# Delta rule: TensorE's loop over heads with four heads in a round in place of two

## What was changed

TensorE's loop has 4 rounds of 16 items (four heads) in place of 8 rounds of 8 items (two heads). The work of an item, its order and its waits are the same, and the other engines' programs are untouched.

```diff
@@ -1318,9 +1318,9 @@
             grams(0, 0)
             turn_v(0)
             pair(0, 0, 0)
-            with pe.Fori(0, H // 2) as pair_of_heads:
-                for hb in range(2 * B):
-                    h, b = pair_of_heads * 2 + hb // B, hb % B
+            with pe.Fori(0, H // 4) as four_heads:
+                for hb in range(4 * B):
+                    h, b = four_heads * 4 + hb // B, hb % B
                     n, n1, b1, p, q = h * B + b, h * B + b + 1, (b + 1) % B, b % 2, (b + 1) % 2
                     level_y(0, n, p)
                     pair(1, n, p)
```

## What the kernel has to compute

```python
# B = 2 sequences of T = 512 in the original, here 4 of 512; H = 16 heads, D = 128, HID = 256
q = short_conv(hidden_states @ Wq, conv_q_w)
k = short_conv(hidden_states @ Wk, conv_k_w)
v = short_conv(hidden_states @ Wv, conv_v_w)
g = (hidden_states @ Wfa @ Wfb).reshape(B, T, H, D)
g = -jnp.exp(A_log) * jax.nn.softplus(g + dt_bias.reshape(1, 1, H, D))
beta = jax.nn.sigmoid(hidden_states @ Wb)
q = l2norm(q.reshape(B, T, H, D)) * D ** (-0.5)
k = l2norm(k.reshape(B, T, H, D))

def step(S, inp):                       # scanned over the 512 tokens
    qt, kt, vt, gt, bt = inp
    S = S * jnp.exp(gt)[..., :, None]
    u = (vt - jnp.einsum('bhk,bhkv->bhv', kt, S)) * bt[..., None]
    S = S + kt[..., None] * u[..., None, :]
    ot = jnp.einsum('bhk,bhkv->bhv', qt, S)
    return (S, ot)
...
o = rmsnorm(o, o_norm_w) * jax.nn.sigmoid(go)
o = o.reshape(B, T, H * D) @ Wo
```

## Baseline

| | |
|---|---|
| time, median of 3 | 2655.03 us |
| profiled execution | 2645.11 us, span 2643.1 us |
| mean granted TensorE clock | 0.944 |
| TensorE matmuls busy | 2301.5 us (87%), 38362 instructions |
| TensorE weight loads busy | 1719.4 us (65%) |
| VectorE busy | 1664.2 us (63%) |
| ScalarE busy | 1417.4 us (54%) |
| GpSimd busy | 1168.1 us (44%) |
| DMA queue q8, kind instruction | 333 packets, 5.46 MB, 0.8% of 16 engines' span |

### Its profile

The page is one execution under the profiler, slowest core; times in us unless marked ns, Lnnn a source line. Parts: engine busy times, 40 slices in busy tenths (PEclk is TensorE's granted clock), DMA queues, the critical chain, the costliest instruction groups (busy, mean ns, idle before and its releaser), DMA issues. The chain is left out here.

```text
span 2643.1 us, 96669 instructions
## 1 busy us (share of the span) xinstructions
PE 2301.5 (87%) x38362; PEld 1719.4 (65%) x38362; DVE 1664.2 (63%) x4410; ACT 1417.4 (54%) x3266; POOL 1168.1 (44%) x1478
## 2 busy tenths in 40 slices
PE   4969786699999999998999999899989999996696
PEld 2435464577777767777777777677777777775364
DVE  4673355476767667776777677676767766776512
ACT  1142213466656666665666666666656665664312
POOL 0002002455555556655565555555555655562100
PEclk9979898699999999999999999999999999997798
DMA  1054830000000000000000000000000000000100
GB/s 59 0 180 122 262 84 16 12 11 8 11 5 11 5 11 5 11 13 5 11 5 11 5 11 5 11 5 13 11 5 11 5 12 5 11 5 1 49 1 32
DMA packets 23886, 69.73 MB, mean 26 GB/s; under 512 B 6850, under 2 KB 16291, under 8 KB 19491
## 3 DMA queue, kind: packets, MB, share of 16 engines
q1 hardware_dynamic: 22690, 60.89, 7.6%
q0 software_dynamic: 768, 2.62, 0.3%
HBM read 58.78 MB, written 4.72 MB: 24 GB/s over the span
## 5 line engine op out<-in xcount | busy, mean ns | idle before, releaser
L1827 POOL TENSOR_TENSOR da_kqP<-da_kqP,da_dec 128x512 f32<-128x512 f32 x449 | 530.8, 1182 | 653.4 <-PE bank L1217 562.4
L1399 DVE SCALAR_TENSOR_TENSOR da_y<-bank,da_hc,da_y 128x511 f32<-128x511 f32 (+2 forms) x585 | 433.6, 741 | 12.0 <-ACT da_y L1621 5.0
L1172 PE MATMUL bank<-da_xs,da_w 128*128 128x512 f16 x1170 | 329.3, 393 | 0.0
L1448 DVE TENSOR_TENSOR da_AT<-bank,da_mask 128x128 f32<-128x128 f32 x385 | 112.1, 291 | 337.4 <-PE bank L1217 312.7
L1252 PE MATMUL bank<-da_MTs,da_Yf 64*64 64x32 f32 x6144 | 256.2, 222 | 75.5 <-ACT da_Yf L1674 61.1
L1830 POOL TENSOR_TENSOR da_kQ<-da_kQ,da_dec 128x256 f32<-128x256 f32 x449 | 306.5, 683 | 0.0
L1252 PEld LDWEIGHTS bank<-da_MTs,da_Yf 64*64 64x64 f32 x6144 | 221.2, 136 | 105.7 <-issue 95.9
L1674 ACT ACTIVATE da_Yf<-bank 128x128 f32<-128x128 f32 x384 | 107.8, 281 | 252.9 <-PE bank L1239 252.7
L1703 ACT ACTIVATE da_U<-bank 128x128 f32<-128x128 f32 x260 | 72.2, 278 | 293.1 <-PE bank L1279 289.6
L1239 PEld LDWEIGHTS bank<-da_M,da_AT 64*64 64x64 f32 x5120 | 177.7, 136 | 78.7 <-issue 55.6
L1239 PE MATMUL bank<-da_M,da_AT 64*64 64x32 f32 x5120 | 213.2, 224 | 0.0
(11 more groups left out here) (298 smaller groups left out, 4794.0 us busy)
## 6 DMA issues: line engine op xcount, KB each, us to landing
ex_wgu<-in_ex_wgu SPq DMA_DIRECT2D x16, 1408.0 KB
ex_wd<-in_ex_wd SPq DMA_DIRECT2D x16, 704.0 KB
da_w_raw<-in_da_w SPq DMA_DIRECT2D x17, 512.0 KB, 3.4
da_wo_raw<-in_da_wo SPq DMA_DIRECT2D x17, 128.0 KB, 2.2
x<-in_x SPq DMA_DIRECT2D x1, 2048.0 KB, 8.1
ex_tab<-ex_xh SPq DMA_DIRECT2D x1, 2048.0 KB, 10.3
ff_w_raw<-in_ff_w SPq DMA_DIRECT2D x1, 2048.0 KB, 9.3
out_x<-x SPq DMA_DIRECT2D x1, 2048.0 KB, 7.5
```

The costliest lines, as they stand in the source:

```text
L1172: mm = mmul(out, w[:, pw, r, :], src[:, px, c, b * L:(b + 1) * L], start=i == 0 and (s >= 3 or c == 0), stop=i == 2 and (s >= 3 or c == KC ...
L1399: v.scalar_tensor_tensor(out=y[:, s, k:L], in0=pj[s][:, 0:L - k], scalar=hc[:, s * TAPS + 3 - k:s * TAPS + 4 - k], in1=y[:, s, k:L], op0=A ...
L1827: g.tensor_tensor(r, r, f[:, :, 0].unsqueeze(1).unsqueeze(3).to_broadcast([P, 2, nb, w_]), ALU.mult).then_inc(scaled, 1)
```

## Expected

TensorE was taken to bound the delta stage; removing 4 of 7 jumps at 6.87 us each gave 27.5 us, reduced to 26 us, so 2629 us, with a range of 2620 to 2641 us.

## On the chip

The kernel now needs 0.71% less time.

With four heads in a round the kernel takes 2641.17 us against 2657.18 us, medians of 13 runs each, which differ by 16.0 us. The means differ a little more: their ratio is 0.9929 with a 95% interval of 0.9904 to 0.9955, and that is 0.71%, or 18.9 us of the 2655 us before. The forecast was 26 us. The single runs of the changed kernel spread from 2619.8 to 2651.5 us. The profiled execution took 2623.15 us, 18 us under the median of its kernel; the profiled one of the kernel before, with 2645.11 us, lay 10 us under its own.

What follows compares the result with a forecast made beforehand.

Steps and rivals of the forecast that it cites:

- TensorE bounds the stage, and what it loses at a jump goes into the end.: Delta stage: TensorE busy 214.77 of 228.13 us in a round's rest, 94%, no other engine past 165 us.
- A jump costs 6.87 us, 3.3 of added idle time and 3.6 of matmuls at a lower clock.: TensorE's jump back: the stretch takes 12.90 us in place of 6.03, 3.26 us added idle, 3.61 us longer matmuls.
- Four jumps less and nothing else; a little off, 26 us.: TensorE's loop: 4 of 7 jumps go, 4 x 6.87 = 27.5 us, cut to 26 us for a dearer first jump or clock dips.
- the way to the slower side: Inside a round: late TensorE instructions, a 0.61 us gap in each of 64 items, 39 us, ending at 2668 us; slower 0.04.

## Looking back

### Why the prediction was right in its mechanism and 7 us too high in its gain

**What made the kernel faster.** TensorE's loop over the heads jumps back three times in place of seven, and a jump back costs about 6.3 us. With 15, 7 and 1 jumps (one, two and eight heads in a round) the kernel took 2704.0, 2654.6 and 2613.3 us in one comparison: 6.2 us a jump upwards, 6.9 us downwards. The work in the place of a removed jump takes 6.01 us where it took 12.90. Behind each of these jumps TensorE stands until its code has come from memory, 3.3 us longer than it would wait there anyway, and then works at half clock for a while.

**"TensorE bounds the stage, and what it loses at a jump goes into the end."** Right. TensorE is busy 94% of a round's rest, and its loop fell from 1912.4 to 1893.4 us, 19.1 us of the 21.9 us by which the profiled span fell.

**"A jump costs 6.87 us, 3.3 of added idle time and 3.6 of matmuls at a lower clock."** Nearly. It was read from the first jump; over all seven the item behind it takes 34.93 us in place of 28.59, so 6.34 us. Both parts are real. The idle time is that of fetching code from memory: behind each of the 38 long jumps in the eight profiles a transfer of 16384 bytes of code starts, and TensorE goes on 1.7 to 1.9 us after its end. A jump over a few instructions, put into the body four times, left no idle time and cost 1.1 us in the mean. With 128 semaphore increments ahead of TensorE's first matmul, which shift all code behind them by 128 instructions, the second gap, 1.1 to 2.1 us inside the first matmuls of line 1217 in the kernels before and after, vanished, and the item behind a jump became 2.7 us shorter. This agrees with the Trainium skill, "Runtime: NRT & Kernel Launch", section "Instruction fetch mechanics": instructions come in blocks of 256, and a taken branch to a block outside the window of two forces a fetch before the engine goes on. The slow matmuls follow from the standing: 28 semaphore increments in place of a jump left TensorE idle for 3.2 us, and the granted clock of the stretch fell to 0.58, with 8.31 us busy for 5.00.

**"Four jumps less and nothing else; a little off, 26 us."** This is the step that failed, by size. The jumps alone gave 4 x 6.34 = 25.4 us in the profile. Measured were 18.9 us (ratio 0.9929, 0.9904 to 0.9955; 16.0 us by the medians) and, in a second comparison of the same two kernels, 24.7 us (0.9907, 0.9875 to 0.9939). I had taken 1.5 us off, both for a first jump dearer than the mean and for what comes back elsewhere. The first alone was 2.1 us over four jumps, so nothing was left for the second. In two profiles of the changed kernel, set against the one profile before, that was 6.3 and 11.0 us, by their loops of 1893.4 and 1898.1 us. These are single executions, which lay 18 and 3 us under the medians of their kernel and 10 us under that of the kernel before, so the sizes below belong to them and not to the medians. The parts:

- More stretches at half clock (1.2 in place of 2.4 GHz) in items that follow no jump: 55 and 68 us of them against 44 us before. Each of 3.4 us costs about 1.45 us, so 3 and 7 more cost 4.4 and 10.2 us.
- Gaps at borders between the 256-instruction pieces of code. The last item of a long round has one or two of them, up to 0.74 us each, and the clock falls behind some: last items took 31.5, 32.3, 32.9 and 29.8 us in one execution and 28.5, 29.4, 29.8 and 30.9 us in the other, in place of 28.5. The half clock in those items is counted above; the gaps outside the jump items came to 5.4 and 3.2 us, against 3.9 us before.
- The three jumps that are left cost 1.1 and 0.3 us more together.

These add up to 7.0 and 9.8 us, against the 6.3 and 11.0.

**"A longer body makes code come late inside a round" (the way to the slower side).** Such gaps exist, but far from one in each item: outside the items behind a jump they came to 5.4 and 3.2 us in the changed kernel and to 3.9 us before, against the 39 us that I had put on them, and they do not belong to the length. With eight heads in a round the same place in the code lost the time, in the middle of the round, the ends took 28.5 us, and the kernel was faster still (ratio 0.9851). With the code shifted by 128 instructions the last items took 28.46 us.

What stays open: why the clock fell more often in the changed kernel's ordinary items. With single profiles of each kernel (44 us before, 48 us with eight heads, 51 us with one head and with the shifted code, 55 and 68 us in the changed kernel, 65 us with the 28 increments and 79 us with the short jump, their own four items left out) chance can't be told from an effect of the change. Why the transfer of a piece of code sometimes starts only 3 to 5 us after TensorE entered the piece before it, and mostly earlier, was not settled either.

### What to carry to other kernels

Look in the waits for idle time before TensorE that ends with "issue" and occurs as often as its loop jumps back; here each such jump cost 6.3 us, some 3.3 us of it idle time that the same work does not have without a jump, and the rest the half clock that followed, so writing more of the loop out paid 16 to 25 us for four jumps and 41 us for six. The price is that of a jump to code that is no longer there while TensorE is the limit; a short loop whose body is one instruction cost 0 to 1.6 us in four tries. Expect part of a small gain on TensorE to vanish or grow with the clock: single runs of one kernel spread by 32 us here.

### What the runs showed of the hardware

- TensorE's code arrives in pieces of 16384 bytes, 256 instructions, about one every 6 us here, and the transfer of the next one mostly starts while the one before it is used. At some borders between pieces TensorE stood, for 0.2 to 0.74 us and once for 1.2 us. At 32 of about 1320 borders in six profiles (behind their first jump, and without the first border behind each jump) there was such a gap, and each time TensorE went on 1.2 to 1.6 us after that piece's transfer had ended. The Trainium skill's section "Instruction fetch mechanics" ("Runtime: NRT & Kernel Launch") calls such a crossing mostly hidden; the traces agree for most borders, and these gaps are the rest.
- Where the jump's target lies in its piece matters. With 79 to 81 instructions left to the first border TensorE stopped twice behind a jump; with about 208 left it stopped once, and the jump was 2.7 us cheaper.
- A semaphore increment in TensorE's program took 0.15 us: 128 of them moved the loop's start by 19 us. 28 of them left the matmuls idle for 3.2 us.
- Behind 2.3 to 3.3 us of standing at a jump, and behind 3.2 us at the increments, the granted clock fell to its half level every time, for 3.4 to 10.2 us in the item. It also fell, mostly for 3.4 us at a time, in items where TensorE hardly stood.
